# Transposing h by way of DRAM, with the aggregation three steps ahead, in a two-layer graph kernel

## The diff under test

For 13 of the 16 halves (all but batch 0 and the last half of the last batch) h is transposed without TensorE: VectorE turns 32x32 blocks of `h1` into `hb`, four transfers store `hb` to DRAM, two fetch it back so that each partition holds a column of h, over the storage of `h1`; ScalarE and VectorE split it from there. The aggregation runs three steps ahead of the scores instead of two, the ring of adjacency tiles has 21 places instead of 20, and the transpose, rounding and residual of the adjacency's tile stand first in a step. y (0, 3) moves into step 0. The places in `SIDE`, `SUMS` and the like move with it.

```diff
-AHEAD, LEAD = 4, 2
-RING = 16 + AHEAD
+AHEAD, LEAD = 4, 3
+RING = 17 + AHEAD
-SIDE = {(6, 1): ("y", 1, 0), (6, 3): ("y", 1, 1), (8, 1): ("h", 1, 0), (8, 3): ("h", 1, 1),
-        (9, 3): ("v", 1, 0), (10, 3): ("v", 1, 1), (11, 2): ("z", 1, 0), (12, 1): ("z", 1, 1),
...
+SIDE = {(5, 2): ("y", 1, 0), (5, 3): ("y", 1, 1), (9, 1): ("h", 1, 0), (9, 2): ("h", 1, 1),
+        (10, 2): ("v", 1, 0), (11, 1): ("v", 1, 1), (11, 3): ("z", 1, 0), (12, 2): ("z", 1, 1),
...
+FIRST = {(0, 2): ("y", 0, 3), (0, 3): None, (1, 1): None, (1, 3): ("h", 0, 2), (2, 1): ("h", 0, 3),
...
+        hb = sb("hb", [P, C // R, QT, R])
+        htf = h1.rearrange("p q c -> p (q c)").rearrange("p (k x) -> p k x", k=CH)
+        ht_dram = nc.dram_tensor("ht_dram", [C, Q], F32).ap()
...
+        def by_pe(a, c):
+            return a == 0 or a == B - 1 and c == 1
...
+        def next_first(b, t):
+            return b + t // 2 > 0 and TILES * (b + 1) + t + AHEAD < TILES * B
...
@@ sync
+            def send_h(a, c):
+                sp.wait_ge(hb_ready, 2 * moved(a, c) + 2)
+                for k in range(CH):
+                    sp.wait_ge(htf_in[k], 16 * moved(a, c))
+                for g in range(G):
+                    sp.dma_start(ht_dram.rearrange("(e l) (g x) -> g l e x", l=R, g=G)[g],
+                                 hb[R * g:R * g + R].rearrange("l e k x -> l e (k x)")).then_inc(hb_out, 16)
+
+            def fetch_h(a, c):
+                sp.wait_ge(hb_out, LOAD * (moved(a, c) + 1))
+                if moved(a, c) > 0:
+                    sp.wait_ge(ht_lo_ready, nth(4, a, 2 * c - 1))
+                for k in range(CH):
+                    sp.dma_start(htf[:, k], ht_dram[P * k:P * k + P]).then_inc(htf_in[k], 16)
...
+                    if t in (7, 15) and b + 1 < B and not by_pe(b + 1, t // KT):
+                        send_h(b + 1, t // KT)
+                        fetch_h(b + 1, t // KT)
...
@@ gpsimd
+                    n = TILES * (b + 1) + t + AHEAD
+                    if next_first(b, t):
+                        adj_lo(n)
...
@@ scalar
-                if kind == "h":
-                    act.wait_ge(ht_done, nth(4, a, n))
+                if kind == "h" and by_pe(a, n // 2):
+                    act.wait_ge(ht_done, n + 1 if a == 0 else n + 3)
                     act.activation(ht_hi[:, n % 2, cols], bank, ACT.Copy).then_inc(ht_hi_ready, 1)
+                elif kind == "h":
+                    act.wait_ge(htf_in[n % 2], 16 * (moved(a, n // 2) + 1))
+                    act.activation(by_tile(ht_hi[:, n % 2, cols]), by_group(htf[:, n % 2]),
+                                   ACT.Copy).then_inc(ht_hi_ready, 1)
...
+                    if next_first(b, t):
+                        adj_hi(n)
...
-                    if t in (7, 15) and b + 1 < B:
-                        h1_relu(b + 1, 0 if t == 7 else 2)
+                    if t in (6, 14) and b + 1 < B:
+                        h1_relu(b + 1, 0 if t == 6 else 2)
...
@@ vector
+            def transpose_h(a, n):
+                k = slice(2 * (n % 2), 2 * (n % 2) + 2)
+                dve.wait_ge(h1_ready, nth(KT, a, 2 * n + 1))
+                dve.wait_ge(hb_out, LOAD * moved(a, n // 2))
+                dve.transpose(hb.rearrange("p e k x -> p k e x")[:, k],
+                              h1[:, k].rearrange("p k (e x) -> p k e x", x=R)).then_inc(hb_ready, 1)
...
+                elif kind == "h" and not by_pe(a, n // 2):
+                    dve.wait_ge(ht_hi_ready, nth(4, a, n))
+                    dve.tensor_tensor(by_tile(ht_lo[:, n % 2, cols]), by_group(htf[:, n % 2]),
+                                      by_tile(ht_hi[:, n % 2, cols]), ALU.subtract).then_inc(ht_lo_ready, 1)
...
+                    if next_first(b, t):
+                        dve.wait_ge(p_ready, nth(TILES, b, t - 1))
+                        transpose_tile(n)
...
@@ tensor
-                elif kind == "h":
+                elif kind == "h" and by_pe(a, n // 2):
...
+                elif kind == "h":
+                    return
...
-            side(("y", 0, 3))
...
                     n = TILES * (b + 1) + t + LEAD
-                    if n < TILES * B:
+                    if b == 0 and t < 2:
+                        aggregate(n - 1)
+                    if n < TILES * B and b + t > 0:
                         aggregate(n)
```

More of the change, by code:

```diff
@@ L12 @@
 EPS = 1e-5
-AHEAD, LEAD = 4, 2
-RING = 16 + AHEAD
+AHEAD, LEAD = 4, 3
+RING = 17 + AHEAD
 HALVES = 6
-SIDE = {(6, 1): ("y", 1, 0), (6, 3): ("y", 1, 1), (8, 1): ("h", 1, 0), (8, 3): ("h", 1, 1),
[4 rows of a table removed]
[L31 to L39, removed]
+SIDE = {(5, 2): ("y", 1, 0), (5, 3): ("y", 1, 1), (9, 1): ("h", 1, 0), (9, 2): ("h", 1, 1),
[4 rows of a table added]
+FIRST = {(0, 2): ("y", 0, 3), (0, 3): None, (1, 1): None, (1, 3): ("h", 0, 2), (2, 1): ("h", 0, 3),
+         (2, 2): None, (2, 3): ("z", 0, 2), (3, 1): None, (3, 2): ("z", 0, 3), (3, 3): ("v", 0, 4),
+         (4, 1): ("v", 0, 5), (4, 3): ("v", 0, 6), (5, 1): ("v", 0, 7)}
+LAST = {(0, 1): ("h", 0, 2), (0, 3): ("h", 0, 3), (1, 1): None, (1, 3): None, (2, 1): ("z", 0, 2),
+        (2, 2): None, (3, 1): ("z", 0, 3), (3, 3): ("v", 0, 4), (4, 1): ("v", 0, 5), (4, 3): ("v", 0, 6),
+        (5, 2): ("v", 0, 7)}
+SUMS = {1: [(1, 1)], 2: [(1, 2)], 3: [(1, 3)], 5: [(1, 4), (1, 5)], 7: [(1, 6)], 8: [(1, 7)], 10: [(2, 0)]}
+H0 = {11: (2, 2), 12: (2, 3), 13: (2, 4), 15: (2, 5), 0: (1, 6), 2: (1, 7)}
 H0_AHEAD = {10: (2, 0), 11: (2, 1)}
@@ L42 @@
 X1B = {8: (1, 0), 9: (1, 1), 0: (0, 2), 2: (0, 3)}
-SUMS_FIRST = {1: [], 2: [(1, 1)]}
-H0_FIRST = {0: None, 1: (1, 5)}
+SUMS_FIRST = {1: [(1, 0)], 2: [(1, 1)], 3: [(1, 2), (1, 3)]}
+H0_FIRST = {0: None, 1: (1, 5), 2: (1, 6), 3: (1, 7)}
 XB_FIRST = {0: (1, 1), 1: None, 2: (1, 2)}
@@ L122, in build @@
         ident = sb("ident", [P, P])
-        ones = sb("ones", [P, P])
         ones_r = sb("ones_r", [P, P], F32R)
+        ones = ones_r.bitcast(F32)
         mhalf = sb("mhalf", [P, QT])
@@ L133, in build @@
         bv_all = sb("bv_all", [P, C])
[L134 to L140, removed]
+        biases = sb("biases", [P, 8])
+        bqk = biases[:, 0:2 * CH].rearrange("p (u k) -> p u k", u=2)
+        bz = biases[:, 4:4 + CH]
+        s0 = biases[:, 6:7]
+        bprod = pf[:, 1, 0:CH]
+        bsum = pf[:, 1, CH:CH + 1]
         w_f = xs[:, 16:18, :]
+        wq_b = hb.rearrange("p e k x -> p (e k x)").rearrange("p (k x) -> p k x", k=CH)[:, :, 0:C + 1]
         wq_f = wq_b[:, :, 0:C]
@@ L201, in build @@
         h1_ready = sem("h1_ready")
+        hb_ready = sem("hb_ready")
+        hb_out = sem("hb_out")
+        htf_in = [sem(f"htf_in{k}") for k in range(CH)]
         a_lo_ready = sem("a_lo_ready")
@@ L248, in planned, with by_dram, moved, next_last @@
             return first[t] if b == 0 and t in first else table.get(t)
+        def by_pe(a, c):
+            return a == 0 or a == B - 1 and c == 1
+        def by_dram(side):
+            return side is not None and side[0] == "h" and not by_pe(side[1], side[2] // 2)
+        def moved(a, c):
+            return NC * (a - 1) + c
         def weight_buf(b, t):
             return t % 4 if b == B - 1 else t % 2
+        def next_first(b, t):
+            return b + t // 2 > 0 and TILES * (b + 1) + t + AHEAD < TILES * B
+        def next_last(b, t):
+            return b + t // 2 == 0
+        def by_tile(cols):
+            return cols.rearrange("p (k g r) -> p k g r", k=QT, g=G)
+        def by_group(cols):
+            return cols.rearrange("p (g k r) -> p k g r", g=G, k=QT)
         def half(tile, j):
@@ L340, in _ @@
             load_rows(6)
-            load_nat(1, 2)
             for b in range(B):
                 for t in range(TILES):
+                    if t in (7, 15) and b + 1 < B and not by_pe(b + 1, t // KT):
+                        send_h(b + 1, t // KT)
+                        fetch_h(b + 1, t // KT)
                     if t % 4 == 3 and 4 * b + t // 4 + 7 < 4 * B:
@@ L457, in _ @@
             rstd_x1(0, 2)
-            add_b0(1, 0)
-            rstd_x1(0, 3)
+            adj_lo(19)
             for b in range(B):
                 for t in range(TILES):
-                    if t in (7, 15) and b + 1 < B:
-                        rstd_x1(b + 1, 1 if t == 7 else 3)
+                    n = TILES * (b + 1) + t + AHEAD
+                    if next_first(b, t):
+                        adj_lo(n)
+                    if t in (6, 14) and b + 1 < B:
+                        rstd_x1(b + 1, 1 if t == 6 else 3)
                     w = weight_buf(b, t)
@@ L471, in _ @@
                     if b == 0 and t == 0:
-                        adj_lo(19)
-                    n = TILES * (b + 1) + t + AHEAD
-                    if n < TILES * B:
+                        rstd_x1(0, 3)
+                    if next_last(b, t):
                         adj_lo(n)
-                    if t in (6, 14) and b + 1 < B:
-                        rstd_x1(b + 1, 0 if t == 6 else 2)
+                    if b == 0 and t == 0:
```

(62 more changed lines are left out.)

## The computation

```python
# B, N, D = 8, 1024, 256
h = jnp.maximum(_layernorm(x), 0.0)
hw = jnp.einsum('bni,io->bno', h, W) + b
x = x + jnp.einsum('bnm,bmo->bno', adj, hw) / adj.sum(-1, keepdims=True)
h = jnp.maximum(_layernorm(x), 0.0)                 # h1 in the kernel
query = einsum('bnd,od->bno', h, Wq) + bq           # key, value likewise
weight = adj * jnp.exp(einsum('bqd,bkd->bqk', query, key))
weight = weight / jnp.sum(weight, axis=2, keepdims=True)
x = x + einsum('bqk,bkd->bqd', weight, value)
```

## Where the time went without the edit

| | before |
|---|---|
| median of 3 runs | 717.45 us (717.14 to 717.92) |
| profiled execution, its own time | 717.26 us |
| its span in the trace | 715.5 us |
| TensorE matmul (PE) busy | 699.8 us, 98% |
| VectorE, ScalarE, GpSimd busy | 454.1, 475.4, 461.9 us |
| granted TensorE clock | 1.00 throughout |
| DMA, mean over the span | 117 GB/s |

### One profiled run, no edit

How to read it: one execution, slowest core, us unless ns; L and a number is a source line. 1 busy time by engine, 2 the same in 40 slices (tenths; PEclk the granted TensorE clock), 3 DMA queues, 4 the chain that set the end, 5 groups by cost and what they waited for, 6 DMA issues and landing times.

```text
span 715.5 us, 12497 instructions
## 1 busy us (share of the span) xinstructions
PE 699.8 (98%) x4230; PEld 621.5 (87%) x4230; DVE 454.1 (63%) x1132; ACT 475.4 (66%) x864; POOL 461.9 (65%) x429
## 2 busy tenths in 40 slices
PE   5998999999999999999999999999999999999997
PEld 5886988989988898888988888898888989888897
DVE  6997666756766666665766756676666754735432
ACT  5678767676766667676676676767776676745443
POOL 5968676676666766576676666766677575653443
PEclk9999999999999999999999999999999999999999
DMA  9996655066542466344662555425755145300101
GB/s 227 251 214 149 175 126 142 31 148 148 148 118 58 120 148 179 87 102 116 155 159 60 118 146 146 127 56 124 188 131 140 38 116 121 85 5 1 30 24 36
DMA packets 99711, 83.93 MB, mean 117 GB/s; under 512 B 8768, under 2 KB 91968, under 8 KB 99648
## 3 DMA queue, kind: packets, MB, share of 16 engines
q1 hardware_dynamic: 98464, 82.35, 47.1%
q10 hardware_dynamic: 1184, 0.79, 0.4%
HBM read 74.71 MB, written 8.39 MB: 116 GB/s over the span
## 4 chain that ended last, share of the span: by engine, by line
PE 89%; ACT 1%; DVE 1%; issue 1%; POOL 0%; DVEq 0%; ACTq 0%
PE att L937 8%; PE att L935 8%; PE att L936 8%; PE agg L935 8%; PE agg L937 8%; PE agg L936 8%; PE bank_s L935 7%; PE bank_s L937 7%; PE bank_s L936 7%; PE bank_t L935 6%; PE bank_t L937 6%; PE bank_t L936 6%; PE bank_t L1113 2%; ACT h L535 0%; DVE xs L739 0%
## 5 line engine op out<-in xcount | busy, mean ns | idle before, releaser
L467 POOL TENSOR_TENSOR lo<-pf,hi 128x512 fp32r<-128x512 f32 x128 | 166.1, 1297 | 186.8 <-ACT hi L640 186.6
L401 POOL TENSOR_TENSOR lo<-a_t,hi 128x512 fp32r<-128x512 f32 x124 | 160.5, 1296 | 6.0 <-ACT hi L508 4.9
L907 DVE TENSOR_TENSOR pf<-bank_s,a_t 128x512 f32<-128x512 f32 x118 | 81.3, 689 | 103.9 <-ACT bank_s L627 103.3
L937 PE MATMUL att<-v_hi,lo 128*128 128x258 f32 x512 | 144.4, 282 | 0.0
L935 PE MATMUL att<-v_hi,hi 128*128 128x258 f32 x512 | 144.2, 282 | 0.0
L936 PE MATMUL att<-v_lo,hi 128*128 128x256 f32 x512 | 144.1, 281 | 0.0
L627 ACT ACTIVATE bank_s<-bank_s,gk 128x512 f32<-128x512 f32 x118 | 77.9, 660 | 87.8 <-PE bank_s L937 86.6
L640 ACT ACTIVATE hi<-pf 128x512 fp32r<-128x512 f32 x128 | 80.8, 631 | 65.2 <-DVE pf L907 61.5
L936 PEld LDWEIGHTS att<-v_lo,hi 128*128 128x128 f32 x512 | 96.5, 189 | 4.3
L935 PEld LDWEIGHTS att<-v_hi,hi 128*128 128x128 f32 x512 | 96.3, 188 | 4.3
L937 PEld LDWEIGHTS att<-v_hi,lo 128*128 128x128 f32 x512 | 96.7, 189 | 0.0
(11 more groups left out here) (181 smaller groups left out, 1456.5 us busy)
## 6 DMA issues: line engine op xcount, KB each, us to landing
rows<-in_adj_dram SPq DMA_DIRECT2D x124, 256.0 KB, 4.7
nat<-in_adj_dram SPq DMA_DIRECT2D x240, 128.0 KB, 2.7
xs<-in_x_dram SPq DMA_DIRECT2D x60, 128.0 KB, 4.0
out_dram<-xs SPq DMA_DIRECT2D x60, 128.0 KB, 2.4
rows<-in_adj_dram SPq DMA_DIRECT2D x6, 128.0 KB, 3.7
xs<-in_x_dram SPq DMA_DIRECT2D x4, 64.0 KB, 2.7
xs<-in_x_dram ACTq DMA_DIRECT2D x4, 64.0 KB, 2.9
rows<-in_adj_dram ACTq DMA_DIRECT2D x2, 128.0 KB, 3.5
```

Source lines behind the costliest of these rows:

```text
L401: pool.tensor_tensor(lo[:, adj_buf(n)], a_t[:, n % RING], hi[:, adj_buf(n)], ALU.subtract).then_inc(a_lo_ready, 1)
L467: pool.tensor_tensor(lo[:, w], pf[:, t % 2], hi[:, w], ALU.subtract).then_inc(p_lo_ready, 1)
L907: dve.tensor_tensor(pf[:, t % 2], score_bank(b, t), a_t[:, (TILES * b + t) % RING], ALU.mult).then_inc(p_ready, 1)
L937: return pe.matmul(dst, l_lo, r_hi, start=False, stop=stop)
```

## Expected

TensorE was taken to bound the kernel: 717.45 us, less 15.2 for the transposes of h leaving it, plus 0.5 for short stalls, gave 702.75 us. The forecast was 703 us, range 699.5 to 709.

## Timing with the edit

Run time went up by 3.0%.

The changed kernel takes 739.25 us (median of 4 runs, 738.55 to 739.88), the kernel before 717.59 us beside it: a ratio of 1.0303, 95% interval 1.0287 to 1.0318. The forecast was 703 us; the change is slower by 21.7 us. The profiled execution took 739.7 us, with a span of 737.5 us.

A forecast was written before the change was run, and what follows sets the result against it.

The forecast's parts named there:

- TensorE bounds, so what leaves its stream leaves the time as long as its partners deliver: Everywhere the change acts: TensorE busy 84.95 of 85 us, other engines 55 to 59, so work removed from TensorE shortens the time.
- The reordering and the lead of three tiles only move matrix work, and were given nothing: Order within steps and aggregation three steps ahead: matrix work is moved, none removed, so no time was added or taken off.
- The y in step 0 was given nothing: Batch 0, step 0: the y placed there moves matrix work without removing any, so no time was counted.
- The transposes give back 15.2 us: TensorE in 13 halves: two groups of h transposes leave, 0.72 and 0.45 us, 1.17 us per half, 15.2 us saved.
- What is added lies off TensorE, and the trip takes 2.4 + 4.0 us: VectorE block transposes, store and fetch of h: some 8 us with issue and wait, within roughly 13; 0.5 us for stalls.
- The way to the other side was a late transfer, 728 us: h returns late, ScalarE stands behind it, TensorE stalls about 2 us in each of 13 halves: 728 us; chance of slower 0.08.

## Looking back

### Why the prediction was wrong

The main cause of the outcome is the new order on ScalarE: the rounding of the adjacency's next tile, which waits for VectorE's transpose, stands ahead of the step's exponential. With that rounding alone put back behind the exponential, the kernel took 722.48 us instead of 739.25, so 16.8 of the 21.7 us lost are tied to it. The order is so dear only together with the trip through DRAM: with the rounding left ahead and all transposes of h back on TensorE, the kernel took 729.01 us.

- **TensorE bounds, so what leaves its stream leaves the time as long as its partners deliver.** The first half held in the main: it was busy for 98% of the span before. The stretch that it was read from lies in batches 1 and 2, though; in batch 0, where y moved, TensorE already idled for 2.7 us of 87 (56 to 143 us of that trace). The condition failed. TensorE's idle time rose from 15.7 to 34.5 us.
- **The reordering and the lead of three tiles only move matrix work, and were given nothing.** This is the step that failed. No matmul needs more time for them, but they tie three engines' fixed orders together. ScalarE's waits for VectorE's transpose rose from 8.4 to 86.1 us in all, and once in each of six batches the exponential began 5.06 us after the start of its scores, instead of 1.79 as in batch 6, and z waited 1.9 us for a bank. In four of them the clock then fell from 2.4 to 1.2 GHz, 1.6 us each. The busy shares of 55 to 59 us in 85 on the other engines gave no hint of it, because it is a matter of order in one step, not of load. The lead of three tiles was not tested by itself; with it kept, the rounding behind the exponential and h on TensorE, batches 1 to 5 took 85.8 to 86.0 us, as before the change (86.0).
- **The y in step 0 was given nothing.** Batch 0 became 11.2 us longer. About 2.8 us of it are matrix work that moved into it: 1.4 us for y, and 1.4 us for one aggregation that batch 6 no longer has. Part of it is the late exponential. Most of the rest is stalls in the first steps: TensorE waited 3.24 us in step 1, and the clock stood at 1.2 GHz until 5.9 us after that wait, by estimate another 3 us lost. With the rounding behind the exponential, putting y back ahead of the loop moved the stall by a step, and taking 2.3 us off ScalarE there as well cut the wait before the second transposes of h from 2.8 to 0.4 us in the trace. The division between the pieces was not settled.
- **The transposes give back 15.2 us.** The sign was right only with the rounding behind the exponential, and the size was not. On TensorE itself the first half of a batch gained 0.93 us, not 1.17; the price read before included a short wait, of about 0.2 us in that trace. With the late exponential away, the kernel by DRAM took 722.48 us and the one with h on TensorE 724.10: 1.6 us in all. The rest was given back: z waits 0.67 us for h's residual in step 1, and loads for the row sums, queued behind the trip, keep ScalarE waiting (11.8 us in six waits) ahead of step 11's exponential.
- **What is added lies off TensorE, and the trip takes 2.4 + 4.0 us.** The store landed in 2.5 us and the fetch in 2.9, and ScalarE never waited for h. But the residuals of h in step 9, read from SBUF while GpSimd was in a subtraction, took 1.01 to 1.44 us against 0.68 from PSUM, and stood just where the new order could not bear a late VectorE; that their length alone did it is not shown. The whole change cost 21.7 us, and all of it but the trip 11.5 (729.01 us). Of these 4.9 came from the rounding's place (724.10 us with it behind), and the other 6.6 lie in batch 0, which took 97.4 us there against 87.7 before the change, less what batch 6 regained.
- **The way to the other side was a late transfer, 728 us.** The side came true, by ScalarE standing in its order as described, but behind VectorE's transpose and not behind a transfer. A late transfer of h came only when provoked: with the row loads put ahead of the store, and two smaller moves, ScalarE waited 27.3 us for h and the kernel took 747.25 us.

### What to carry to other kernels

When an engine of fixed order gets a filler ahead of a step's critical operation, ask what the filler waits for: if its source is another engine's late work, the critical operation inherits that lateness, and putting the filler directly behind it took 16.8 us off here. Read such a change step by step, from the starts of one recurring matmul, and look at the batch in which some of the work is missing: here the batch without the next-but-one batch's statistics, row sum and ReLUs, whose step took 6.3 us instead of 8.8 to 9.9, pointed at the cause before any run. Work taken off the bottleneck counts only with the price of its replacement on the engines that release the bottleneck, where their operands lie and what runs beside them included.

### What the runs showed of the hardware

- The same pause of 1.86 us on TensorE was followed by a fall of the granted clock to half in batches 1, 2, 4 and 5 and not in batches 0 and 3; a fall cost about 1.6 us. A pause of 0.5 us with h on TensorE was followed by none in batches 1 to 5.
- VectorE's subtraction of 128x512 took 0.68 us with one source in PSUM. With both in SBUF it took 0.68 us where GpSimd was idle or began later, and 1.01 to 1.44 us where GpSimd was already in a subtraction, ending 0.55 us after that one in all 14 cases of the changed kernel; with the rounding behind the exponential the longest took 1.78 us.
- The stores of 128 KB, issued four at a time, landed in 2.5 us in the median, and in 4.7 us behind 1 MB of loads on the same queue.
